# Per-sequence weights for the second modulated layer, a clip on GpSimd, and written-out engine orders

## The diff under test

The weights of the second modulated layer are multiplied by style and demodulation once per sequence (GpSimd scales an identity joined to the gate weights, TensorE multiplies by the layer's matrix, VectorE applies the style). The attention output then goes through one product that gives tokens and gate logits. The former product, the scaling of the attention by the style and the scaling behind the product go; one copy of the reciprocals from PSUM comes in. The layer's bias is added where the expert tile is transposed, and to the logits by a vector made at the start. The clip moves from VectorE to GpSimd, which reads ScalarE's result from SBUF. GpSimd adds the opposite products in pairs before VectorE sums them. Subtractions and weight sums use fewer, larger instructions. The loops over `s` become written-out orders on all four engines; the loads of the early tiles are in another order. The index of the winning expert is found with one operation less in the same chain.

```diff
...
+            def clip(g):
+                gp.wait_ge(s_y_aff, g + 1)
+                if g:
+                    gp.wait_ge(s_inp_sb, g)
+                gp.tensor_scalar(ypad[:, :, 1:L + 1], tiles(yaff[:, :]), CLAMP, -CLAMP, ALU.min, ALU.max).then_inc(s_y_clip, 1)
+
+            def modulated_in(g):
+                gp.wait_ge(s_setup_done, 1)
+                gp.wait_ge(s_gate_sb, 1)
+                if g > 1:
+                    gp.wait_ge(s_wg_ps, g - 1)
+                scale = demod[:, 2, g * G:(g + 1) * G].unsqueeze(2).to_broadcast([P, G, C + NE])
+                gp.tensor_tensor(wg_in[g % 2][:, :, :], identg[:, :].unsqueeze(1).to_broadcast([P, G, C + NE]), scale,
+                                 ALU.mult).then_inc(s_wg_in, 1)
...
+                gp.tensor_tensor(qk8[:, :, :, :].rearrange("p k d h -> p (k d) h"), q, qo, ALU.mult).then_inc(s_qk8_all, 1)
+                gp.wait_ge(s_qk8_all, g + 1)
+                lo, hi = (qk8[:, :, i * D // 2:(i + 1) * D // 2, :].rearrange("p k d h -> p k (d h)") for i in range(2))
+                gp.tensor_tensor(qk4[:, :, :, :].rearrange("p k d h -> p k (d h)"), lo, hi, ALU.add).then_inc(s_qk8_sb, 1)
...
-            for s in range(NG + 5):
-                if 0 <= s - 1 < NG:
-                    opposite_products(s - 1)
-                    score_products(s - 1, 1)
-                if s - 4 == NG - 1:
-                    send(0, 0, 0)
-                    send(1, 1, 0)
-                if 0 <= s - 4 < NG:
-                    scatter(s - 4)
-                if 0 <= s - 1 < NG:
-                    last_value_products(s - 1)
-                if s < NG:
-                    gp.wait_ge(s_kext_sb, s + 1)
-                    score_products(s, 0)
...
+            modulated_in(0); clip(0); modulated_in(1); modulated_in(2); modulated_in(3); clip(1); modulated_in(4)
+            score_products(0, 0); opposite_products(0); score_products(0, 1); modulated_in(5); clip(2)
+            score_products(1, 0); score_products(1, 1); modulated_in(6); modulated_in(7); last_value_products(0)
+            clip(3); opposite_products(1); score_products(2, 0); score_products(2, 1); last_value_products(1)
+            opposite_products(2); clip(4); score_products(3, 0); score_products(3, 1); opposite_products(3)
+            last_value_products(2); clip(5); score_products(4, 0); score_products(4, 1); opposite_products(4)
+            last_value_products(3); clip(6); scatter(0); score_products(5, 0); score_products(5, 1)
+            opposite_products(5); last_value_products(4); clip(7); scatter(1); score_products(6, 0)
+            score_products(6, 1); opposite_products(6); last_value_products(5); scatter(2); score_products(7, 0)
+            score_products(7, 1); scatter(3); opposite_products(7); last_value_products(6); scatter(4)
+            last_value_products(7); scatter(5); scatter(6); send(0, 0, 0); send(1, 1, 0); scatter(7); send(2, 2, 0)
+            send(3, 0, 1); send(4, 1, 1); send(5, 2, 1); send(6, 0, 2); send(7, 1, 2); send(8, 2, 2)
...
+            def modulated(g):
+                pe.wait_ge(s_wg_in, g + 1)
+                if g:
+                    pe.wait_ge(s_wg_sb, g)
+                for k in range(G):
+                    last = mm(zl[:, k, 0:C + NE], matsT[:, 5, :], wg_in[g % 2][:, k, :], start=True, stop=True)
+                last.then_inc(s_wg_ps, 1)
...
-            def out_product(g):
+            def gate_and_tokens(g):
                 pe.wait_ge(s_attT_sb, g + 1)
-                mm(ps_d, matsT[:, 4, :], attT[:, :], start=True, stop=True).then_inc(s_z_ps, 1)
-
-            def gate_and_tokens(g):
-                pe.wait_ge(s_zT_sb, g + 1)
+                pe.wait_ge(s_rinvT_sb, g + 1)
                 if g:
                     pe.wait_ge(s_mine_sb, g)
+                    pe.wait_ge(s_base_sb, g + 1)
                 for k in range(G):
-                    last = mm(zl[:, k, 0:C + NE], zT[:, k * P:(k + 1) * P], identg[:, :], start=True, stop=True)
+                    last = mm(zl[:, k, 0:C + NE], attT[:, k * P:(k + 1) * P], wg[:, g * G + k, :], start=True, stop=True)
...
+            head_product(0); keep_busy(2, 512); modulated(0); keep_busy(1, 512); head_hidden(0); keep_busy(1, 512)
+            head_out(0); modulated(1); tokens_x2(0); head_product(1); keys(0); modulated(2); tokens_keys(0)
+            head_hidden(1); modulated(3); head_out(1); score_sums(0, 0); tokens_x2(1); keys(1); head_product(2)
+            score_tokens(0, 0); tokens_keys(1); score_sums(0, 1); modulated(4); score_tokens(0, 1); head_hidden(2)
+            modulated(5); score_sums(1, 0); head_out(2); score_sums(1, 1); tokens_x2(2); keys(2); head_product(3)
...
+            value_sums(6, 0); ranks(5); score_tokens(7, 1); reciprocals(6); z_transpose(0, 0); value_sums(6, 3)
+            z_transpose(0, 1); gate_and_tokens(6); value_sums(7, 0); z_transpose(0, 2); up(0, 0); value_sums(7, 1)
+            ranks(6); up(0, 1); value_sums(7, 3); reciprocals(7); up(0, 2); value_sums(7, 2); z_transpose(1, 0)
+            down_next(0, 0); gate_and_tokens(7); z_transpose(1, 1); down_next(0, 1); up(1, 0); up(1, 1)
+            z_transpose(1, 2); ranks(7); down_next(0, 2); up(1, 2); z_transpose(2, 0); down_next(1, 0)
+            down_next(1, 1); z_transpose(2, 1); up(2, 0); z_transpose(2, 2); up(2, 1); up(2, 2); down_next(1, 2)
+            down_next(2, 0); down_next(2, 1); down_next(2, 2)
...
-                affine4(ps_a, ps_a, of(demod, 0, g), vec[:, 3:4]).then_inc(s_y_aff, 1)
+                if g:
+                    act.wait_ge(s_y_clip, g)
+                affine4(yaff, ps_a, of(demod, 0, g), vec[:, 3:4]).then_inc(s_y_aff, 1)
...
-            def exps2(g):
-                a_(ps_e[:, 2, :, :], ps_e[:, 2, :, :], ACT.Exp, scale=SCALE).then_inc(s_e2, 1)
+            def exps23(g):
+                act.wait_ge(s_sub_ps, 2 * g + 2)
+                act.wait_ge(s_e3, g + 1)
+                a_(ps_e[:, 2:4, :, :], ps_e[:, 2:4, :, :], ACT.Exp, scale=SCALE).then_inc(s_e2, 1)
...
-            def att_style(g):
-                for k in range(G):
-                    act.wait_ge(s_av_ps[k], g + 1)
+            def reciprocals_in(g):
+                act.wait_ge(s_rinvT_ps, g + 1)
                 if g:
                     act.wait_ge(s_attT_sb, g)
-                affine4(attS, ps_av, of(styles, 2, g), 0.0).then_inc(s_attS_sb, 1)
-
-            def z_out(g):
-                act.wait_ge(s_z_ps, g + 1)
-                if g:
-                    act.wait_ge(s_zt_ps, g)
-                affine4(zT, ps_d, of(demod, 2, g), vec[:, 7:8]).then_inc(s_zT_sb, 1)
+                a_(rinvT[:, :], ps_d, ACT.Copy).then_inc(s_rinvT_sb, 1)
...
-            def clip(g):
-                dve.wait_ge(s_y_aff, g + 1)
-                ts(ypad[:, :, 1:L + 1], tiles(ps_a[:, :]), CLAMP, -CLAMP, ALU.min, ALU.max).then_inc(s_y_clip, 1)
...
+                n = D // 2
+                both = bass.AP(tensor=qk4, offset=half * 2 * n * HALF,
+                               ap=[[G * n * HALF, P], [n * HALF, 2], [0, 2], [1, HALF], [HALF, n]])
...
-                for k in (2 * half, 2 * half + 1):
-                    last = tt(ps_e[:, k, :, :], ps_e[:, k, :, :], mx[:, k, :].unsqueeze(1).to_broadcast([P, H, H]), ALU.subtract)
-                last.then_inc(s_sub_ps, 1)
+                tt(ps_e[:, ks, :, :], ps_e[:, ks, :, :], mx[:, ks, :].unsqueeze(2).to_broadcast([P, 2, H, H]),
+                   ALU.subtract).then_inc(s_sub_ps, 1)
 
             def weight_sums(g):
-                dve.wait_ge(s_e3, g + 1)
-                v.reduce_sum(esum[:, 3, :], e3[:, :, :].rearrange("p s h -> p h s"), AX)
                 dve.wait_ge(s_e01, g + 1)
                 dve.wait_ge(s_e2, g + 1)
-                v.reduce_sum(esum[:, 0:3, :], slots_last(ps_e[:, 0:3, :, :]), AX).then_inc(s_esum_sb, 1)
+                if g:
+                    dve.wait_ge(s_rinv_sb, g)
+                v.reduce_sum(esum[:, :, :], slots_last(ps_e[:, :, :, :]), AX).then_inc(s_esum_sb, 1)
...
-                dve.wait_ge(s_attS_sb, g + 1)
-                dve.wait_ge(s_rinvT_ps, g + 1)
-                if g:
-                    dve.wait_ge(s_z_ps, g)
-                tt(attT[:, :], attS[:, :], ps_d, ALU.mult).then_inc(s_attT_sb, 1)
+                for k in range(G):
+                    dve.wait_ge(s_av_ps[k], g + 1)
+                dve.wait_ge(s_rinvT_sb, g + 1)
+                if g:
+                    dve.wait_ge(s_zt_ps, g)
+                tt(attT[:, :], ps_av[:, :], rinvT[:, :], ALU.mult).then_inc(s_attT_sb, 1)
+
+            def modulated_out(g):
+                dve.wait_ge(s_wg_ps, g + 1)
+                style = styles[:, 2, g * G:(g + 1) * G].unsqueeze(2).to_broadcast([P, G, C + NE])
+                tt(wg[:, g * G:(g + 1) * G, :], zl[:, :, 0:C + NE], style, ALU.mult).then_inc(s_wg_sb, 1)
...
+            mix(0); modulated_out(0); states(0); residual(0); modulated_out(1); modulated_out(2); mix(1); states(1)
```

(78 more changed lines are left out.)

318 lines of the change are left out of this document (136 added, 182 removed).

## The program it belongs to

```python
def modulated(x, cond, aff_w, aff_b, w, b):      # both modulated layers have this form
    style = cond @ aff_w.T + aff_b
    w_mod = w[None] * style[:, None, :]
    demod = rsqrt(sum(w_mod * w_mod, axis=2) + eps)
    return einsum('bni,boi->bno', x, w_mod * demod[:, :, None]) + b

y = clip(modulated(x, cond, ...), -256, 256)
inp = mix * y + (1 - mix) * shifted_by_one_token(y)
h = relu(inp @ W_in.T + b_in)
states = scan(state * decay + h)                 # over the tokens
x2 = x + states @ W_out.T + b_out
kx = modulated(x2, cond, k_...).reshape(B, N, 16, 8)
A = softmax(einsum('bnhd,bnjd->bnhj', kx, kx) / sqrt(8))     # heads against heads, per token
z = modulated(einsum('bnhj,bnjd->bnhd', A, kx).reshape(B, N, 128), cond, o_...)
e = argmax(softmax(z @ gate_w))                  # one of 8 experts per token
out = x2 + prob[e] * (gelu(z @ w1[e] + b1[e]) @ w2[e] + b2[e])
```

## Where the time went without the edit

| what | value |
|---|---|
| time, median of 3 runs | 297.39 us (295.88 to 297.87) |
| time of the profiled execution | 295.57 us |
| its span | 293.8 us |
| TensorE matmul busy | 254.8 us (87%) |
| VectorE busy | 210.7 us (72%) |
| ScalarE busy | 185.0 us (63%) |
| GpSimd busy | 167.3 us (57%) |
| chain that ended last | PE 34%, POOL 26%, issue 18%, DVE 9%, ACT 5% |

### Profiler output for the unedited kernel

One profiled execution on the slowest core, in us unless ns is written; L12 is line 12 of the kernel. 1 busy time (PEld: TensorE's weight loads), 2 busy tenths in 40 slices (PEclk: granted clock), 3 DMA queues, 4 the chain that ended last, 5 costly groups with the idle time before them and its releaser, 6 DMA issues.

```text
span 293.8 us, 6386 instructions
## 1 busy us (share of the span) xinstructions
PE 254.8 (87%) x1813; PEld 215.4 (73%) x1814; DVE 210.7 (72%) x470; ACT 185.0 (63%) x509; POOL 167.3 (57%) x121
## 2 busy tenths in 40 slices
PE   4979789999999999999999887976839999999950
PEld 4623558778778787887788777965729999999940
DVE  1531497897997998989979989744844766767640
ACT  1648366686675776867746535577246888888820
POOL 4001829359089598596794985616662545544550
PEclk9999999999999999999999997998997999999995
DMA  6951010000100201301002023123453433434300
GB/s 176 395 214 36 2 37 0 8 31 0 38 0 3 108 2 40 90 0 72 3 0 74 1 48 98 45 64 101 148 161 82 98 95 90 107 100 104 82 11 0
DMA packets 17287, 20.31 MB, mean 69 GB/s; under 512 B 2854, under 2 KB 14186, under 8 KB 17008
## 3 DMA queue, kind: packets, MB, share of 16 engines
q1 hardware_dynamic: 14256, 13.32, 16.7%
q0 software_dynamic: 2784, 6.33, 6.0%
q10 hardware_dynamic: 224, 0.37, 0.4%
HBM read 12.49 MB, written 7.97 MB: 70 GB/s over the span
## 4 chain that ended last, share of the span: by engine, by line
PE 34%; POOL 26%; issue 18%; DVE 9%; ACT 5%; SPq 2%; DMA 2%; POOLq 1%; ACTq 1%; DVEq 0%
POOL qk L388 11%; POOL av L405 9%; PE ps_e L584 8%; PE bank L573 8%; PE bank L451 6%; POOL expert_rows L414 4%; PE bank L584 4%; PE ps_e L573 3%; PE bank L460 2%; DVE av L1026 2%; POOL qk L396 1%; ACT bank L698 1%; SPq L314 1%; PE ps_zl L555 1%; SPq L277 1%
## 5 line engine op out<-in xcount | busy, mean ns | idle before, releaser
L388 POOL TENSOR_TENSOR qk<-kext 128x1792 f32<-128x1792 f32 x16 | 55.3, 3454 | 24.4 <-ACT kext L761 24.4
L451 PE MATMUL bank<-identg,av 128*128 128x128 f32 x512 | 60.8, 275 | 4.1 <-POOL av L405 4.1
L451 PEld LDWEIGHTS bank<-identg,av 128*128 128x128 f32 x512 | 57.2, 143 | 9.6 <-POOL av L405 5.8
L421 POOL DMA_INDIRECT out_dram<-x2s,oid x39 | 38.3, 982 | 37.8 <-DVE x2s L1167 34.6
L405 POOL TENSOR_TENSOR av<-e,kext 128x2048 f32<-128x2048 f32 x8 | 34.6, 4321 | 37.5 <-ACT e L785 37.5
L1026 DVE TENSOR_TENSOR av<-ps_e,kext 128x2048 f32<-128x2048 f32 x24 | 54.7, 2282 | 0.2 <-ACT ps_e L779 0.2
L414 POOL DMA_INDIRECT expert_rows<-rows,pos x32 | 31.3, 979 | 18.6 <-DVE pos L1082 10.5
L584 PE MATMUL ps_e<-w2s,qk 128*128 x208 | 29.7, 287 | 5.1 <-ACT qk L839 5.1
L451 PEld LDWEIGHTS bank<-identg,qk 128*128 128x128 f32 x256 | 28.7, 143 | 6.7 <-issue 3.5
L573 PE MATMUL bank<-zt,w1t 128*128 128x128 f32 x208 | 28.9, 283 | 4.7 <-ACT zt L829 4.7
L451 PE MATMUL bank<-identg,qk 128*128 128x128 f32 x256 | 30.9, 274 | 1.3 <-POOL qk L388 1.1
(11 more groups left out here) (166 smaller groups left out, 492.8 us busy)
## 6 DMA issues: line engine op xcount, KB each, us to landing
rest<-expert_rows SPq DMA_DIRECT2D x39, 65.0 KB, 1.9
zin<-expert_rows SPq DMA_DIRECT2D x39, 64.0 KB
w1s<-in_w_dram SPq DMA_DIRECT2D x1, 2048.0 KB, 7.9
w2s<-in_w_dram SPq DMA_DIRECT2D x1, 2048.0 KB, 12.4
x_in<-in_xT_dram SPq DMA_DIRECT2D x7, 256.0 KB, 2.7
expert_rows<-tail SPq DMA_DIRECT2D x9, 129.0 KB, 3.3
out_dram<-x2s,oid POOLq DMA_INDIRECT x39
b2s<-in_b_dram SPq DMA_DIRECT2D x1, 512.0 KB, 13.2
```

The costliest lines, as they stand in the source:

```text
L388: gp.tensor_tensor(dst, q, qo, ALU.mult).then_inc(s_qk_sb, 1)
L421: gp.indirect_dma_start(out_rows, bass.IndirectOffsetOnAxis(ap=oid[u][:, 0:1], axis=0), orow[u], None, bounds_check=T - 1, oob_is_err=Fals ...
L451: return mm(dst, src, ident, is_transpose=True, start=start, stop=stop)
```

## On the chip

Faster: a run takes 6.6% less time than it did.

The changed kernel takes 276.66 us (275.68 to 278.26, four runs); the ratio to the kernel before is 0.9336 (95% interval 0.9262 to 0.941). For this comparison the kernel before has a fourth run of 294.90 us, which brings its median from 297.39 to 296.63 us. The profiled execution took 275.83 us with a span of 274.0 us, 19.8 us less than before.

A forecast was written before the change was run, and what follows sets the result against it. The prediction took TensorE and GpSimd together to set a period of about 18.6 us. From 297.4 us it took 7 us for six periods and 4 us behind the groups: 286 us, 277 to 295 in 8 of 10 cases.

The forecast's parts named there:

- 7 us were forecast for six periods: Eight-group pipeline: the period falls from 19.76 to about 18.6 us, 1.15 us less over six periods.
- 4 us for the stretch behind the last group: From 200 to 222 us, TensorE busy only 13.70 of 22 us: hand-placed orders fill some, 4 us gained.
- the wait of GpSimd for the exponential: Ahead of GpSimd's value products: 2.8 us, ending on exponentials that wait in turn for VectorE's subtractions.
- The period of 18.6 us: Group pipeline after the change: about 18.6 us per period, set by TensorE and GpSimd together.
- The work taken off VectorE: Each period: clip 0.68 us, about half of opposite sums (2 x 0.62), merging perhaps 0.4; some 1.6 us less.
- The clip on GpSimd: GpSimd's queue: clip adds 1.0 us, short addition 0.4, estimated from its product rate; with scatters about 18 us.
- the per-sequence weights as free: First four periods, engines less full: making the weights costs each engine some 0.7 to 1 us per group.
- the late loop: The loop from 222 us on: keeps its instructions and its time.
- The way to the other side: GpSimd's clip behind long products makes each group's head 2 us late; periods grow, about 303 us; slower given 0.07.

The follow-up runs named there:

- the two mixtures: Against the kernel before: all new operations in the former orders, 305.7 us; all former operations in the new orders, 312.35 us.

## Afterwards

### Why the prediction had the right side and too small a gain

The forecast was 286 us with a range down to 277; the median is 276.66 us. The gain was 20 us (296.63 to 276.66), not 11: 7 us were forecast for six periods and 4 us for the stretch behind the last group. In what follows a period is the time between GpSimd's score products of one group and of the next; the kernel before took 19.8 us for one.

**The main cause.** The gain comes from the changed operations and the written-out orders together. With the new operations in the former loops the kernel took 305.7 us (1.037 of the kernel before), with the former operations in the new orders 312.35 us (1.064), with both 276.66 us (0.934). Divided at the score products, two stretches hold nearly all of it. From the first group's to the third's the time fell from 38.21 to 28.27 us, and that is the orders: with the former operations in the new orders it took 28.84 us, with the new operations in the former loops 45.91 us. The five periods behind it fell from 19.78 to 17.92 us each (-9.3 us), and neither part alone made them shorter (21.89 us with the former operations in the new orders, 19.98 us with the new ones in the former loops). The rest is small: +1.5 us at the start, -1.4 from the last group's score products to its scatter, -0.5 behind.

**The step that failed: the orders were priced at nothing in the periods.** The forecast took only the removed work, 1.15 us in each of six periods. It read the wait of GpSimd for the exponential, 2.8 us of the period it looked at, as a symptom of VectorE's lateness and not as a place in a queue that an order can change. In the first three groups, before scatters fill part of it, that wait was 6.8, 7.8 and 8.0 us. In the new orders GpSimd makes the next group's score products in that time. From the first to the third group's score products it was not busy for 14.6 us before and for 3.7 us now; that is the 9.9 us, for which the sum had no term.

**The period of 18.6 us: 0.7 too long.** The five periods took 17.92 us each, 1.86 less than before instead of 1.15. By the forecast's own rows TensorE came to 18.1 us a period (19.11 us busy less 1.0 for the removed product) and GpSimd to about 18; it took 18.6, above both. (15.69 us busy and 1.0 and 0.4 for the new work make 17.1; the 18 comes out only with the 0.9 us of gaps between the four instructions of a scatter, which the forecast doesn't name.) Both limits exist, one behind the other in time. In the first three of the five periods, 18.11 us each, TensorE was busy 54.23 of 54.34 us and VectorE 52.34. Eight more transposes per group, 0.87 us, made these three 2.10 us longer, 0.70 each. From 107 us on, where GpSimd also scatters, GpSimd waited for no other engine but for 0.3 us until its last value products had ended at 174.5 us; the two periods there took 17.93 and 17.34 us. The second of them and the 22.66 us behind it stayed within 0.02 us when the clip went back to VectorE; with eight more transposes on TensorE they grew by 0.00 and 0.32 us. For TensorE and VectorE the limit isn't sharp: with the clip back on VectorE, 0.68 us per group, the kernel took 281.06 us, and of the 2.5 us that the five periods gained in length 0.32 lay in the first three together and 2.15 in the fourth.

The Trainium skill, Trainium Kernel Development and Optimization, section Performance Expectations, warns that matmul busy time is a bad measure of how near a kernel is to its best rate, since matmuls are pipelined, and points to the share of weight loads among others. The trace fits: over the five periods the matmuls show 99% and the weight loads 87%, and of a dose of 0.87 us only 0.70 came through where the matmuls show nearly 100%.

**What made the periods short.** In the old orders GpSimd's value products began within 0.1 us of the exponential that they need, and GpSimd waited 24.7 us for it in five groups. In the new orders other products stand between, and that wait is absent. VectorE is then busy 97% of the time (86.85 of 89.61 us). Removed work is needed for this: the 90.70 us that VectorE was busy in five periods before don't fit into the 89.61 us of now. Left as it was, that work would have let the orders give at most 8.2 of the 9.3 us. Without fitting orders removed work gives nothing: in the former loops VectorE was busy 16.82 us in 20 and the steady period was 20.08.

**The work taken off VectorE: the size was right.** The forecast had 1.6 us per period. Measured: clip 0.68, opposite sums 2 x 0.24, weight sums 1.54 to 1.21, four subtractions of 0.38 to two of 0.69: about 1.6 us.

**The clip on GpSimd: too dear.** The forecast took 1.0 us for the clip, from the rate of the two-input products, and 0.4 for the addition; they took 0.62 and 0.46 us. It also counted a scatter in each period, while up to 107 us there is none: GpSimd is busy 12.9 us of the 17.35 from 57.93 to 75.28 us, and 15.2 us per period in the mean of five. On operations with one input the Trainium skill, GPSIMD Engine Reference, section Engine selection, says that GpSimd is roughly at line rate there and about half as fast with two; the trace agrees, with 0.62 us here (from SBUF) against 0.68 on VectorE (from PSUM) for the clip, and 4.32 against 2.28 us for the value products.

**The start.** The forecast had the per-sequence weights as free. The first score products came 1.5 us later than before, the first value products 7.7 us later. Most of the 7.7 is no loss, since the second group's score products (6.84 us) now stand ahead of them. The weights do take time: GpSimd makes its part of them for all 32 sequences there, eight instructions of 1.09 us. With the former operations, and so without the weights, in the new orders the first value products came at 47.02 us instead of 50.26.

**The end.** The forecast took 4 us. From the last value products to the last group's scatter the time fell by 8.5 us (26.95 to 18.41), from the last score products to the same scatter by 1.4 us, because the new orders let other work stand between the two; the late loop gave 0.5. How much the end gave depends on the mark, so the 4 us can be called neither right nor wrong. That the forecast had the right side is in part luck: it priced the removed work alone, and that work without the new orders made the kernel slower (305.7 us).

**The way to the other side.** The forecast's rival was 303 us, with each group's head 2 us late behind GpSimd's long products. That delay shows as waits of ScalarE for the clip of 2.2 us in five periods. It was small because the clips stand where their input arrives: GpSimd itself waited 2.6 us for it.

**What the runs did not settle.** For the kernel before I read one circle across the engines as its period. Taking a 2.28 us value product out of it made the kernel slower (304.64 us), because TensorE's value sums moved into the circle. With GpSimd's value products alone put back ahead of the next group's score products the changed kernel took 321.88 us, through another circle than the old one. Both show that a place in one queue decides; neither shows that the circle which I read is what held the old period. How much of the two mixtures' slowness comes from the places that I chose for the operations that have no old place is open: another choice for two of them gave 309.17 instead of 305.7 us. So the runs show that neither part alone gave a gain as built here; that no placing could is not shown.

### What to carry to other kernels

When several engines are busy 75 to 97% of the time and wait for each other, price a change of order by the waits it can remove, not by the work it removes; the work gives a floor for the period, and the order decides how near to it the kernel comes. Test operations and orders apart only with care: an order is made for its operations, and a mixture can be slower than either. Divide two pipelines at a mark that means the same in both orders, and at more than one; by one mark the end gained 8.5 us here and by the other 1.4. To see whether an engine is the limit, add a known dose of work to it and read how much of it comes through, stretch by stretch: here 0.70 of 0.87 us came through in the first periods and nothing in the last ones, where another engine's queue was full.

### What the runs showed of the hardware

A clip with one input of 512 elements per partition took GpSimd 0.62 us from SBUF and VectorE 0.68 us from PSUM, while a product with two inputs of 2048 took 4.32 us on GpSimd and 2.28 on VectorE. Merging four subtractions of 256 elements (0.38 us each by the 0.76 for a pair) into two of 512 (0.69) saved 0.07 us a pair. With GpSimd's value products put ahead of the next group's score products (321.88 us in all), TensorE was not busy for 35.6 us of 140, and its granted clock fell to a mean of 0.88, between its two levels of 1.2 and 2.4 GHz:

```profile
60.00:200.00 140.00, 104.44 (x726) 92.93 (x725) 97.26 (x169) 61.73 (x151) 85.77 (x44) 0.88 0.06 19
```
